# A selective state-space layer: how its first chunk makes x, u and the W_x products

### What is the reference?

```python
proj = hidden_states @ W_in.T
x, gate = proj[..., :D_IN], proj[..., D_IN:]
xpad = jnp.pad(x, ((0, 0), (K - 1, 0), (0, 0)))
xc = conv_b
for j in range(K):                       # K = 4 taps
    xc = xc + conv_w[:, j] * xpad[:, j:j + L, :]
x = jax.nn.silu(xc)                      # called u in the kernel
ssm = x @ W_x.T
ts, Bm, Cm = ssm[..., :R], ssm[..., R:R + N], ssm[..., R + N:]
ts, Bm, Cm = rms_forward(ts), rms_forward(Bm), rms_forward(Cm)
dt = jax.nn.softplus(ts @ W_dt.T + b_dt)
# then a scan over the tokens with exp(dt * A), dt * u, Bm and Cm
```

### Which lines change?

In chunk 0 alone:

- The odd tiles are convolved on VectorE, in four steps that each wait for the one before (the bias goes in with the first tap), into `u[:, m]` in SBUF; tanh and u then read from there. The even tiles stay with TensorE and the diagonals.
- The W_x product of each tile is issued by itself, as soon as its u is there, and some stand between the x tiles; their sum goes to another bank (`ps_o`).
- x goes round five PSUM banks instead of three (two of them from `ps_h`, not in use yet).
- VectorE makes the diagonals of tiles 0 and 2 first and those of 1 and 3 after u 1 and u 3; GpSimd makes those of 4 and 6 before 5 and 7. Semaphores are renumbered accordingly.

The diff, cut to its core:

```diff
-    def x_bank(m):
-
+    def x_bank(m, first=False):
+
+        if first:
+            return (ps_m[:, 0], ps_m[:, 1], ps_s, ps_h[:, 0], ps_h[:, 1])[m % 5][:, 0:CH]
         return ps_m[:, m % 3, 0:CH] if m % 3 < 2 else ps_s[:, 0:CH]
+
+    def on_dve(m):
+        return m % 2 == 1
+
+    MADE_DIAG = {0: 4, 2: 8, 1: 16, 3: 24}
+    MADE_CONV = {1: 12, 3: 20, 5: 28, 7: 32}
...
-    wx_bank = ps_m[0:RDT + 2 * NS, 1, 0:CH]
+    def wx_bank(first):
+        return (ps_o if first else ps_m[:, 1])[0:RDT + 2 * NS, 0:CH]
...
             if m == 0 and not first:
                 pe.wait_ge(S["t3_lo"], n * TT)
-            if m < 2:
-                if not first:
-                    pe.wait_ge(S["gate_sg"], (n - 1) * KI + (KI - 1 + m))
+            if first:
+                if m in (2, 7):
+                    take_s(S["u_done"], m + 1)
+                elif m > 4:
+                    pe.wait_ge(S["u_done"], m - 4)
...
+        def wx_first(k):
+            pe.wait_ge(S["u_done"], k + 1)
+            mm = pe.matmul(wx_bank(True), W["wx"][:, k], u[:, k, :], start=(k == 0), stop=(k == KI - 1))
+            if k == KI - 1:
+                mm.then_inc(S["wx_mm"], 1)
...
-                pe.wait_ge(*((S["diag_done"], (m + 1) * TAPS) if m < DG else (S["diag_more"], (m - DG + 1) * TAPS)))
+                pe.wait_ge(*((S["made"], MADE_DIAG[m]) if m < DG else (S["diag_more"], ((m - DG) // 2 + 1) * TAPS)))
...
-        for m in range(KI):
-            if m > 2:
-                convolve(0, m - 2, True)
+        for m in range(3):
             x_tile(0, m, True)
-            if m == 2:
-                convolve(0, 0, True)
-        convolve(0, KI - 2, True)
-        convolve(0, KI - 1, True)
-        wx(0)
+        convolve(0, 0, True)
+        x_tile(0, 3, True)
+        x_tile(0, 4, True)
+        convolve(0, 2, True)
+        wx_first(0)
+        x_tile(0, 5, True)
+        convolve(0, 4, True)
+        wx_first(1)
+        x_tile(0, 6, True)
+        wx_first(2)
+        x_tile(0, 7, True)
+        wx_first(3)
+        convolve(0, 6, True)
+        for k in range(DG, KI):
+            wx_first(k)
+        pe.sem_inc(S["conv_pe"], KI // 2)
...
-            if not (first and m < 2):
-
+            if not first:
                 act.wait_ge(S["conv_pe"], n * KI + (m - 1))
+            elif m > 1:
+                act.wait_ge(*((S["made"], MADE_CONV[m - 2]) if on_dve(m) else (S["conv_pe"], m // 2)))
...
-            act.wait_ge(S["conv_pe"], value(n, KI, m))
+            if not first:
+                act.wait_ge(S["conv_pe"], value(n, KI, m))
+            elif on_dve(m):
+                act.wait_ge(S["made"], MADE_CONV[m])
+            else:
+                act.wait_ge(S["conv_pe"], m // 2 + 1)
...
-            nc.scalar.activation(th[:, m % 2], x_bank(m), ACT.Tanh).then_inc(S["tanh_done"], 1)
+            nc.scalar.activation(th[:, m % 2], u[:, m] if first and on_dve(m) else x_bank(m, first), ACT.Tanh).then_inc(S["tanh_done"], 1)
...
-        for m in range(DG, KI):
+        for m in (4, 6, 5, 7):
...
+        def convolve_first(m):
+
+            dve.wait_ge(S["xw_done"], 3 * m + 3)
+            done = MADE_CONV[m] - TAPS
+            nc.vector.tensor_scalar(u[:, m], xw[:, 1, 0:CH], taps[:, m, 0:1], taps[:, m, TAPS:TAPS + 1], ALU.mult, ALU.add)\
+              .then_inc(S["made"], 1)
+            for tap in range(1, TAPS):
+                dve.wait_ge(S["made"], done + tap)
+                nc.vector.scalar_tensor_tensor(u[:, m], xw[:, 1, tap:tap + CH], taps[:, m, tap:tap + 1], u[:, m], ALU.mult, ALU.add)\
+                  .then_inc(S["made"], 1)
...
+        def diagonals(m):
+            for tap in range(TAPS):
+                nc.vector.tensor_scalar(diag_t[:, m, tap], W["ident"][:], taps[:, m, tap:tap + 1], None, ALU.mult)\
+                  .then_inc(S["made"], 1)
...
-        for m in range(DG):
-            for tap in range(TAPS):
-                nc.vector.tensor_scalar(diag_t[:, m, tap], W["ident"][:], taps[:, m, tap:tap + 1], None, ALU.mult)\
-                  .then_inc(S["diag_done"], 1)
+        diagonals(0)
+        diagonals(2)
         dve.wait_ge(S["begun"], 3)
-        for m in range(KI):
+        for m in range(0, KI, 2):
+            convolve_first(m + 1)
             make_u(0, m, True)
+            make_u(0, m + 1, True)
+            if m < DG:
+                diagonals(m + 1)
```

More of the change, by code:

```diff
@@ L1154, in layer_1 @@
     ps_o = ps("ps_o1", [P, D], c)
-    S = sems("w1_loaded begun diag_done diag_more aexp_done aneg_done "
+    S = sems("w1_loaded begun made diag_more aexp_done aneg_done "
              "xa_loaded x3_loaded nms_a nms_b aggr_a veps_a rstd_a nm_a nmr_a norm_a "
@@ L1316, in x_tile @@
                 pe.wait_ge(S["t3_lo"], n * TT)
-            if m < 2:
-                if not first:
-                    pe.wait_ge(S["gate_sg"], (n - 1) * KI + (KI - 1 + m))
+            if first:
[3 more added lines that the diff above has]
+                    pe.wait_ge(S["u_done"], m - 4)
+            elif m < 2:
+                pe.wait_ge(S["gate_sg"], (n - 1) * KI + (KI - 1 + m))
             else:
@@ L1325, in x_tile @@
             cols = slice(m * P, (m + 1) * P)
-            products(pe, x_bank(m), [(W["wi_h"][:, k, cols], W["wi_l"][:, k, cols]) for k in range(KD)], h3)\
+            products(pe, x_bank(m, first), [(W["wi_h"][:, k, cols], W["wi_l"][:, k, cols]) for k in range(KD)], h3)\
                 .then_inc(S["x_mm"], 1)
@@ L1360, in wx @@
             for k in range(KI):
-                mm = pe.matmul(wx_bank, W["wx"][:, k], u[:, k, :], start=(k == 0), stop=(k == KI - 1))
+                mm = pe.matmul(wx_bank(False), W["wx"][:, k], u[:, k, :], start=(k == 0), stop=(k == KI - 1))
             mm.then_inc(S["wx_mm"], 1)
+        def wx_first(k):
[3 more added lines that the diff above has]
+                mm.then_inc(S["wx_mm"], 1)
         def turn_ss(n):
@@ L1382, in convolve @@
             if first:
-                pe.wait_ge(*((S["diag_done"], (m + 1) * TAPS) if m < DG else (S["diag_more"], (m - DG + 1) * TAPS)))
+                pe.wait_ge(*((S["made"], MADE_DIAG[m]) if m < DG else (S["diag_more"], ((m - DG) // 2 + 1) * TAPS)))
+            elif n == 1 and m == 1:
+                pe.wait_ge(S["made"], MADE_DIAG[3])
+                pe.wait_ge(S["diag_more"], DG * TAPS)
             for tap in range(TAPS):
-                pe.matmul(x_bank(m), diag_t[:, m, tap], xw[:, m % 2, tap:tap + CH], start=(tap == 0), stop=False)
-            pe.matmul(x_bank(m), W["cb"][:, m * P:(m + 1) * P], W["ones"][32:34, :], start=False, stop=True)\
+                pe.matmul(x_bank(m, first), diag_t[:, m, tap], xw[:, m % 2, tap:tap + CH], start=(tap == 0), stop=False)
+            pe.matmul(x_bank(m, first), W["cb"][:, m * P:(m + 1) * P], W["ones"][32:34, :], start=False, stop=True)\
                 .then_inc(S["conv_pe"], 1)
@@ L1677, in x_in @@
             act.wait_ge(S["x_mm"], value(n, KI, m))
-            if not (first and m < 2):
+            if not first:
                 act.wait_ge(S["conv_pe"], n * KI + (m - 1))
+            elif m > 1:
+                act.wait_ge(*((S["made"], MADE_CONV[m - 2]) if on_dve(m) else (S["conv_pe"], m // 2)))
             nc.scalar.activation(xw[:, m % 2, 0:TAPS - 1], hist[:, m], ACT.Copy).then_inc(S["xw_done"], 1)
             bias = W["b_in"][:, m:m + 1]
-            nc.scalar.activation(xw[:, m % 2, TAPS - 1:], x_bank(m), ACT.Identity, scale=1.0 / WS, bias=bias)\
+            nc.scalar.activation(xw[:, m % 2, TAPS - 1:], x_bank(m, first), ACT.Identity, scale=1.0 / WS, bias=bias)\
               .then_inc(S["xw_done"], 1)
             act.wait_ge(S["xw_done"], n * (3 * KI) + (3 * m + 1))
-            nc.scalar.activation(hist[:, m], x_bank(m)[:, CH - TAPS + 1:CH], ACT.Identity, scale=1.0 / WS, bias=bias)\
+            nc.scalar.activation(hist[:, m], x_bank(m, first)[:, CH - TAPS + 1:CH], ACT.Identity, scale=1.0 / WS, bias=bias)\
               .then_inc(S["xw_done"], 1)
         def x_tanh(n, m, first):
-            act.wait_ge(S["conv_pe"], value(n, KI, m))
+            if not first:
[4 more added lines that the diff above has]
+                act.wait_ge(S["conv_pe"], m // 2 + 1)
             if not (first and m < 2):
@@ L1734, in d_u, with ss_in @@
             op.then_inc(S["du_done"], 1)
-        def ss_in(n):
+        def ss_in(n, first=False):
             act.wait_ge(S["wx_mm"], n + 1)
-            nc.scalar.activation(ss_t[:], wx_bank, ACT.Copy).then_inc(S["ss_in"], 1)
+            nc.scalar.activation(ss_t[:], wx_bank(first), ACT.Copy).then_inc(S["ss_in"], 1)
         def squares(n):
@@ L1863, in _ @@
                 x_tanh(0, m - 1, True)
-        ss_in(0)
+        ss_in(0, True)
         squares(0)
@@ L2107, in make_u @@
                 dve.wait_ge(S["dtu_done"], n * 2)
-            nc.vector.scalar_tensor_tensor(u[:, m], th[:, m % 2], 1.0, x_bank(m), ALU.add, ALU.mult).then_inc(S["u_done"], 1)
```

(3 more changed lines are left out.)

### Where does the old version spend its time?

The page is one execution under the profiler, slowest core; times in us unless marked ns, Lnnn a source line. Parts: engine busy times, 40 slices in busy tenths (PEclk is TensorE's granted clock), DMA queues, the critical chain, the costliest instruction groups (busy, mean ns, idle before and its releaser), DMA issues.

```text
span 1596.5 us, 25296 instructions
## 1 busy us (share of the span) xinstructions
PE 1376.4 (86%) x8781; PEld 985.8 (62%) x8781; DVE 1260.6 (79%) x1688; ACT 919.7 (58%) x2465; POOL 1078.8 (68%) x959
## 2 busy tenths in 40 slices
PE   6789999999999588699799789789889979977666
PEld 4567667776776466467557557557656746745543
DVE  5684674556332389989999999999999999999993
ACT  3333342324321666767767777687687687785640
POOL 0353333221322498898998998999899899899970
PEclk9699999999999889799999999999999999999688
DMA  9431321200001200200200110110020030020001
GB/s 337 160 106 35 106 80 55 79 28 27 15 28 32 67 1 1 93 1 1 79 29 1 54 53 1 53 54 1 20 88 1 1 106 1 1 76 18 1 1 40
DMA packets 32531, 77.17 MB, mean 48 GB/s; under 512 B 3810, under 2 KB 4866, under 8 KB 31892
## 3 DMA queue, kind: packets, MB, share of 16 engines
q1 hardware_dynamic: 32404, 75.55, 14.2%
HBM read 66.99 MB, written 8.55 MB: 47 GB/s over the span
## 4 chain that ended last, share of the span: by engine, by line
POOL 18%; DVE 18%; PE 15%; ACT 9%; issue 8%; DVEq 0%; ACTq 0%; POOLq 0%
DVE h L2081 11%; POOL dbu L1906 10%; POOL h L1928 6%; DVE acc L2094 5%; PE ps_h L1422 3%; PE ps_o L1446 3%; ACT ps_a L1629 3%; PE ps_m L1385 1%; PE ps_h L1410 1%; PE ps_m L160 1%; POOL dbu L1910 1%; PE ps_m L162 1%; PE ps_m L161 1%; ACT ab L1714 1%; ACT ab L1733 1%
## 5 line engine op out<-in xcount | busy, mean ns | idle before, releaser
L2081 DVE TENSOR_TENSOR_SCAN h<-ps_a,carry,dbu 128x512 f32<-128x512 f32 x512 | 627.0, 1266 | 18.7 <-ACT carry L1642 7.0
L1906 POOL TENSOR_TENSOR dbu<-dtu,b_all 128x1024 f32<-128x1024 f32 x256 | 604.1, 2360 | 30.3 <-DVE h L2081 16.8
L1629 ACT ACTIVATE ps_a<-dt,a_neg 128x256 f32<-128x256 f32 (+1 forms) x1024 | 444.5, 469 | 152.8 <-DVE h L2081 152.0
L1422 PE MATMUL ps_h<-ident,h 128*128 128x128 f32 x1536 | 230.7, 293 | 128.4 <-DVE acc L2094 114.3
L1422 PEld LDWEIGHTS ps_h<-ident,h 128*128 128x128 f32 x1536 | 182.7, 149 | 186.4 <-DVE h L2081 146.1
L2094 DVE SCALAR_TENSOR_TENSOR acc<-ps_h,c_cur,acc 128x512 f32<-128x512 f32 x384 | 267.6, 737 | 8.0 <-PE ps_h L1422 7.7
L710 POOL TENSOR_TENSOR hid_l<-hid,hid_h 128x256 f16<-128x256 f32 (+1 forms) x88 | 77.2, 880 | 158.4 <-ACT hid_h L601 158.3
L1928 POOL TENSOR_TENSOR h<-h,c_all 128x1024 f32<-128x1024 f32 x64 | 150.9, 2358 | 13.2 <-ACT carry L1642 13.2
L593 ACT ACTIVATE sil<-ps_gu 128x256 f32<-128x256 f32 (+1 forms) x88 | 34.0, 386 | 179.0 <-PE ps_gu L162 179.0
L160 PE MATMUL ps_m<-h_h,wi_h 128*128 128x256 f16 x440 | 122.3, 278 | 6.0 <-PEq L150 2.4
L162 PE MATMUL ps_m<-h_h,wi_l 128*128 128x256 f16 x440 | 121.7, 277 | 0.0
(11 more groups left out here) (345 smaller groups left out, 2846.0 us busy)
## 6 DMA issues: line engine op xcount, KB each, us to landing
b_all<-bt_scratch SPq DMA_DIRECT2D x32, 512.0 KB, 4.1
wm<-in_wmod SPq DMA_DIRECT2D x7, 1024.0 KB, 5.3
wo<-in_wmod SPq DMA_DIRECT2D x5, 1024.0 KB, 10.2
xa<-in_x SPq DMA_DIRECT2D x8, 512.0 KB, 4.5
stage<-in_W_in SPq DMA_DIRECT2D x4, 1024.0 KB
x_scratch<-x SPq DMA_DIRECT2D x8, 512.0 KB, 3.1
c_all<-bt_scratch SPq DMA_DIRECT2D x8, 512.0 KB, 6.1
x<-x_scratch SPq DMA_DIRECT2D x8, 512.0 KB, 3.7
```

The lines of the kernel that those rows point to most:

```text
L1422: tr = pe.transpose(ps_h[:, t, j * P:(j + 1) * P], h[:, s % RING, j, t * P:(t + 1) * P], W["ident"][:])
L1629: ex = nc.scalar.activation(ps_a[:, j, j % 2:], dt[:, m, j % 2:], ACT.Exp, scale=a_neg[:, m, st:st + 1])
L1906: nc.gpsimd.tensor_tensor(dbu[:, s % AHEAD], dtu[:], b_all[:, st, :].unsqueeze(1).to_broadcast([P, DG, CH]), ALU.mult).then_inc(S["db_mul" ...
L2081: nc.vector.tensor_tensor_scan(h[:, s % RING, two].rearrange("p j t -> p (j t)"), ps_a[:, two].rearrange("p j t -> p (j t)"), dbu[:, s % A ...
```

### How fast was the old version?

| | before |
|---|---|
| time, median of 3 runs | 1601.76 us (1599.7 to 1602.21) |
| the profiled execution, its own time | 1598.3 us |
| its span | 1596.5 us |
| TensorE busy | 1376.4 us, 86% |
| VectorE busy | 1260.6 us, 79% |
| GpSimd busy | 1078.8 us, 68% |
| ScalarE busy | 919.7 us, 58% |
| mean granted clock of TensorE | 0.953 |
| first `xw` copy of layer 1, start | 495.38 us |
| copy of the W_x products of chunk 0, start | 527.06 us |
| first exponentials for the scans, start | 542.81 us |

### What was expected?

TensorE was taken to bound the serial first chunk of layer 1: 8.1 us of convolutions less, 1.8 us of products added, net 6.3 us, plus 2.6 us behind, gave 8.9 us and 1593 us, range 1590 to 1597.

### Did it help?

The kernel needs nearly the same time, 0.45% less.

| | before | after |
|---|---|---|
| time, median of 9 runs each, taken side by side | 1600.11 us (1596.04 to 1603.47) | 1593.46 us (1589.08 to 1596.07) |
| ratio to before, 95% interval | | 0.9955 (0.9941 to 0.9969) |
| span of the profiled execution | 1596.5 us | 1592.5 us |
| first matmul of layer 1, start | 493.68 us | 496.48 us |
| from there to the copy of the W_x products | 33.38 us | 25.03 us |

The kernel became faster by 6.65 us in the medians. The ratio says 7.2 us, with an interval of 5.0 to 9.4 us. The spans differ by only 4.0 us, because layer 1, behind a layer 0 that is the same code in both, happened to begin 2.8 us later in the profiled execution after. So the two traces are compared from the first matmul of layer 1 on: the stretch that was changed is 8.35 us shorter.

The account below looks back on a forecast made before the run.

Parts of the forecast that it names:

- Four convolutions less on TensorE, 8.1 us: First chunk of layer 1: four of eight convolutions leave TensorE, 4 x 2.03 = 8.1 us less before the last one ends.
- Four W_x products ahead of the last convolution, 1.8 us: First chunk of layer 1: four W_x products move ahead of TensorE's last convolution's end, adding 4 x 0.46 = 1.8 us.
- The part behind it, from 4.7 to 2.1 us: From TensorE's last convolution to ScalarE's copy: 4.7 us becomes one tanh, two u, one product and handoffs, 2.6 us less.
- The sum: Layer 1's first chunk, up to the copy: net 6.3 us before the last convolution's end plus 2.6 us behind, 8.9 us.
- VectorE with room, at 1.8 us for a convolution: VectorE, first chunk: four steps make 1.8 us per convolution; 3.6 or 2.6 us work per pair against TensorE's 5.6 us.
- Five banks keep TensorE from waiting: x tiles of the first chunk: with five banks TensorE never waits on a u; no separate size given.
- Nothing gives it back: Behind the copy: everything starts earlier by the same amount and steady iterations keep their pace, so the 8.9 us stays.
- The way to the other side: Crossed ScalarE-VectorE waits stretch pairs past 6.7 us, or idle gaps lower TensorE's clock: about 1606 us; chance of slower 0.04.

### Why was the prediction right, and what it mis-sized?

**The main cause.** The stretch is that from the first matmul of layer 1 to the copy of the W_x products of chunk 0, on which dt, the exponentials and the scans depend. TensorE bounded it: before the change it had no idle time from the first matmul to its last convolution, and waited 0.93 us for the last u behind it. The change moved four of the eight convolutions from TensorE to VectorE, which had room. That brought 8.35 us in the stretch, measured twice, with the granted clock low at its start (33.38 to 25.03 us) and without (31.72 to 23.37 us). With the four convolutions put back on TensorE, and with them the order of its work and the diagonals that they need, but with the single W_x products and the five banks kept, the kernel took 1.0002 times the time of before (0.9990 to 1.0015), and the stretch 34.79 us. With the convolutions moved and the W_x products together at the end it kept 7.5 us of the 8.35: 8.4 us of work left TensorE, and 0.9 us came back because it then waited 1.79 us, and not 0.93, for the last u.

**Four convolutions less on TensorE, 8.1 us.** Right, and a little low: from its first convolution to the end of its last TensorE went from 23.1 us to 14.7 us when the convolutions alone were moved, 8.4 us less. The prediction took 2.03 us from a convolution behind an x tile. The two that stood directly behind another convolution took 2.14 us (520.22 to 522.36), and none stands so once the odd tiles are gone.

**Four W_x products ahead of the last convolution, 1.8 us.** This is the term that was mis-sized: they cost 2.6 us. The prediction took 0.46 us each from the row of eight in succession (3.67 us). Singly, one cost 0.65 us on average, and 0.76 us between an x tile and a convolution. Net, the part ahead of the last convolution's end shrank by 5.8 us and not 6.3.

**The part behind it, from 4.7 to 2.1 us.** Right in size: 4.70 to 2.11 us. The prediction reached 2.1 us by one tanh, two u, one product and an estimate of the handoffs. In the trace TensorE works through its last four products in 2.07 us without idle time, beside the tanh and u, and that is as long. That the two agree is in part luck.

**The sum.** 8.9 us were predicted for the stretch, and 8.35 us measured: the convolutions gave 0.25 us more and the products cost 0.8 us more than forecast. That the time came within half a microsecond of the 1593 us forecast is luck. It was counted from 1601.76 us, and side by side the kernel before took 1600.11 us, so that 6.65 us of gain in the medians reached what 8.9 us were to reach.

**VectorE with room, at 1.8 us for a convolution.** Right in what it led to, a little low in size: the four convolutions took 1.96 to 2.15 us. Their three steps that multiply by a tap from each partition's own scalar and add took 0.484 us each in the median, and not the 0.42 us of a u, which has a constant for the scalar. The first step, with two such scalars but one tile to read, took 0.41 us in three of four. Whether the scalar or the shifted reading of `xw` makes the 0.06 us was not tried. The Trainium skill, page "VectorE: DVE Perf Modes", section "The TRN2 errata — SBUF-src ops pay a fixed extra latency per instruction", gives (N + 151) / 0.96 ns for an fp32 tensor_tensor addition of N elements; for 256 elements that is an estimate of 0.424 us. The u steps, another instruction with two tiles to read, come to it at 0.42 us, and the steps of the convolution are 0.06 us above it.

**Five banks keep TensorE from waiting.** Right, and only in the new order: with three banks it waited 0.93 and 0.36 us for a u, and the stretch grew by 1.42 us. With the convolutions on TensorE the same five banks brought nothing (33.38 us with five and with three). The single W_x products behave likewise: worth 0.84 us beside convolutions on VectorE, and a loss of 1.41 us beside convolutions on TensorE (34.79 against 33.38 us). A TensorE that always has work gains nothing from being allowed to start sooner.

**Nothing gives it back.** Not shown in full. Everything behind the copy did start earlier: at the copy of C in each of the eight chunks by 7.8 to 8.1 us when the two executions with the low clock at the start of layer 1 are compared, and by 8.4 to 9.9 us for the two without. But the clock that TensorE was granted later differed between executions of one and the same kernel, and moved the end by more than the mis-sized term. Behind the copy the changed kernel took 1067.10 us in one execution and 1065.85 us in the other, the kernel before 1065.56 and 1067.58 us. The means of the two, 1092.13 and 1089.22 us against 1098.94 and 1099.30 us, counted from the first matmul of layer 1, differ by 8.4 us, but two executions each do not settle a microsecond. More comes from all eight profiled executions, since the code behind the copy is the same in all of them but for two waits in the second chunk: the four of kernels with convolutions on VectorE took 1065.1 to 1068.6 us there, the four with all convolutions on TensorE 1065.6 to 1067.6 us, and both groups 1066.6 us in the mean. That speaks against a systematic loss, though the spread within a group leaves one of a microsecond possible. The time ratio, 7.2 us with 5.0 to 9.4, holds both the full 8.35 us and a microsecond less. A second series, six executions against fifteen, had medians 9.1 us apart (1592.53 against 1601.61 us), with a ratio of 0.9951 (0.9929 to 0.9973). Whether a loss below a microsecond is left stays open.

**The way to the other side** (crossed waits between ScalarE and VectorE, or a falling clock, for about 1606 us). It did not happen: TensorE had no idle time between its first x tile and its last convolution, so no crossed wait reached it. The clock did fall in one execution while dt was made, behind the copy, to 0.84, and that took 0.5 us, not the gain.

### What carries over to other kernels?

Where one engine never idles in a serial stretch, count only the work that leaves it: moving four 2.0 us convolutions to an engine with room took 8.4 us off it and brought 7.5 us by itself, while more buffers brought nothing, and an earlier start of other work on the same engine a loss of 1.4 us, as long as the convolutions stood there. Price a small matmul where it will stand: singly between other work it cost 0.57 to 0.77 us, in a row of its own kind 0.46 us. And compare traces from a mark at the start of the changed stretch, at like clock: the spans of the two first profiles said 4.0 us where the stretch had lost 8.35 us.

### What did the runs show of the hardware?

- The granted clock at the start of layer 1 is not the kernel's. Two executions of one kernel, with the same 2.41 us of idle time before the first matmul, had 0.68 and 1.00 in the first 3.5 us, and the kernel before had 0.67 and 1.00 in its two; the stretch took 1.66 us longer with the fall in both kernels (33.38 against 31.72, 25.03 against 23.37). The Trainium skill, page "TensorE: Matmul & The Clock Gate", section "What's actually happening", says that the window in which the chip judges activity is free-running and does not start with the kernel, so that the same kernel changes its clock at other points from run to run. The traces agree in that the same code, in the middle of a kernel, had 0.68 in one execution and 1.00 in another; that a window is the cause they do not show.
- What stands ahead of a convolution sets its time: one behind a W_x product took 2.00 us, one behind another convolution and its bias 1.99 us, and one behind an x tile 1.89 us, all at a granted clock of 1.00. So it is not the change of type alone that costs, as a W_x product is float32 like the convolution. What is held up, the weight load or the matmul, was not tried.
- The first matmul of layer 1, behind a layer 0 that is the same code in all kernels, lay between 493.7 and 497.8 us in eight executions, and at 493.7 and 496.1 us in two of the kernel before.
